# Four layers of a small transformer stack in one program block

### Which function is being tuned?

```
x = x + _layernorm(_L0_attn_ref(_layernorm(x), ...))  # 16 heads of 8, causal in blocks of 128
x = x + _layernorm(_L0_ffn_ref(_layernorm(x), ...))   # SwiGLU: 8 experts, top 2, and a shared one
x = x + _layernorm(_L1_attn_ref(_layernorm(x), ...))  # RWKV: scan over 512 steps in log space, then an FFN
x = x + _layernorm(_L1_ffn_ref(_layernorm(x), ...))   # ReLU: 15 experts, top 3, and a shared one
```

```
router_probs = softmax(x @ router)
topk_probs, topk_idx = top_k(router_probs, TOP_K)
coef = sum(one_hot(topk_idx, E) * topk_probs[..., None], axis=2)
```

### Which lines change?

The four functions no longer open a block. Each returns its five engine programs as functions, and one block runs them one after the other on each engine, with no barrier between the layers. Tiles get addresses from hand-drawn areas of SBUF; tiles of a layer share addresses with tiles of the layers before it, and signals guard the reuse of areas, of banks (which are assigned anew) and of `x`.

- SwiGLU's first router chain, the norms of its first two sequences and the split of its gate and up weights into a high and a low part run at fixed units of the attention's last sequence.
- RWKV's first products on TensorE stand ahead of the experts' last down products; the experts' last norm and addition are interleaved with RWKV's first steps.
- The ReLU router's first chain moves from RWKV's last sequence to the one before it; its constant fills move one further; the split of the second expert weights moves from the start of the ReLU layer into RWKV's end.
- The weight loads for layers three and four, which stood after the attention's last sequence on the SP queue, are issued in its sequences 2 and 3, ahead of the next sequence's maxima.
- The waits on `x_loaded` in the norms and routers, with the register moves ahead of them, are dropped.

The core of the diff, without changes of indentation:

```diff
 def sync(sp):                                   # attention
         ...
         if b == 0:
             sp.wait_ge(constants, constants_count)
             load_next(sp)
+        if b == 2:
+            load_last(sp)
+        if b == 3:
+            load_last_2(sp)
         if b + 1 < SEQS:
             send_max(b + 1, 0)
-    load_last(sp)
 ...
 def gpsimd(pool):                               # attention, unit u of sequence b
+    if b == SEQS - 1 and u == 2:
+        r.norm.take_power(pool, 0)
+    if b == SEQS - 1 and u == 5:
+        r.norm.take_power(pool, 1)
+    if b == SEQS - 1 and u == 7:
+        r.split_x(pool, 0, 0)
+    if b == SEQS - 1 and u == 9:
+        sw.low_bits(pool)
 ...
 def scalar(act):                                # attention
+    if b == SEQS - 1 and u == 3:
+        r.normalize(act, 0, first=True)
+    if b == SEQS - 1 and u == 5:
+        r.move_xT(act, 0, 0)
+    if b == SEQS - 1 and u == 6:
+        sw.high_bits(act)
+    if b == SEQS - 1 and u == 8:
+        r.exponents(act, 0)
+    if b == SEQS - 1 and u == 11:
+        r.normalize(act, 1)
+    if b == SEQS - 1 and u == 13:
+        r.move_coef(act, 0, 0)
 ...
 def tensor(pe):                                 # attention
+    if b == SEQS - 1 and u == 5:
+        r.move_x(pe, 0, first=True)
+    if b == SEQS - 1 and u == 7:
+        r.take_logits(pe, 0)
+    if b == SEQS - 1 and u == 13:
+        r.move_parts(pe, 0)
 ...
 def vector(dve):                                # attention
+    if b == SEQS - 1 and u == 2:
+        r.take_moments(dve, 0)
+        sw.fill(dve)
+    if b == SEQS - 1 and u == 3:
+        r.take_moments(dve, 1)
+    if b == SEQS - 1 and u == 9:
+        r.shift(dve, 0)
+        r.choose(dve, 0)
 ...
 def tensor(pe):                                 # RWKV
     pe.wait_ge(filled, 5)
     project_k(0)
+    before.last_down(pe)
+    pe.wait_ge(before.hidden_done, before.hiddens)
     project_vr(0)
 ...
     def body(b, after=2):
-        move_x1(b)
         if after == 0:
+            r.move_parts(pe, 0)
+        move_x1(b)
+        if after == 1:
             r.move_x(pe, 0, first=True)
         project_gate(b)
-        if after == 0:
+        if after == 1:
             r.take_logits(pe, 0)
         ffn(b)
 ...
 def vector(dve):                                # RWKV
     for n in range(2):
         clip(0, n)
+    before.last_moments(dve)
     first.take_moments(dve, 2)
     recurrence(0)
 ...
 def gpsimd(pool):                               # RWKV
     first.second_power(pool, 1)
+    before.last_power(pool)
     past(0, 0)
     past(0, 1)
+    before.last_add(pool)
 ...
 def scalar(act):                                # RWKV
     for n in range(4):
         exponent(0, n)
+    before.last_apply(act)
     first.move_xT(act, 1)
 ...
+    with nc.Block() as block:
+        @block.tensor
+        def _(pe):
+            at.tensor(pe)
+            experts.tensor(pe)
+            rwkv.tensor(pe)
+            relu.tensor(pe)
 ...
```

More of the change, by code:

```diff
@@ L1 @@
+import math
+from collections import namedtuple
 import numpy as np
@@ new lines, in swiglu_experts_layer, with weighed_by, sync @@
+    gated = sb("gated", [P, 2, TOK])
+    hidden = sb("hidden", [P, DEEP, TOK])
+    weighed = sb("weighed", [P, DEEP, TOK])
+    yn = sb("yn", [P, TILES, C])
+    gate_up = sem("gate_up")
+    tanh_done = sem("tanh_done")
+    gated_done = sem("gated_done")
+    hidden_done = sem("hidden_done")
+    weighed_done = sem("weighed_done")
+    summed = sem("summed")
+    def weighed_by(n):
+        return n // STEPS * PAIRS + n % STEPS
+    def sync(sp):
+        for b in range(SEQS):
+            r.keep(sp, b)
+            for i in range(PAIRS):
+                if b >= 1:
+                    sp.wait_ge(weighed_done, (b - 1) * PAIRS + i + 1)
+                for half in range(2):
+                    sp.dma_start(coefs[half * D:(half + 1) * D, i, :],
+                                 r.kept[b, 2 * i + half:2 * i + half + 1, :].to_broadcast([D, TOK]))\
+                      .then_inc(slot_loaded[i], 16)
@@ new lines, in gpsimd, with add, weigh, body @@
+    def gpsimd(pool):
+        def add(b):
+            pool.wait_ge(yn_done, 4 * b + 4)
+            xs = x[:, bass.ds(4 * b, TILES), :]
+            pool.tensor_tensor(xs, xs, yn[:, :, :], ALU.add).then_inc(x_added, 1)
+        def weigh(b, i):
+            n, m = b * STEPS + i, b * PAIRS + i - 1
+            pool.wait_ge(hidden_done, n + 1)
+            pool.wait_ge(slot_loaded[i - 1], 2 * 16 * (b + 1))
+            if n >= DEEP:
+                pool.wait_ge(summed, n + 1 - DEEP)
+            pool.tensor_tensor(weighed[:, n % DEEP, :], hidden[:, n % DEEP, :], coefs[:, i - 1, :], ALU.mult)\
+                .then_inc(weighed_done, 1)
+        def body(b, p):
+            last = b == SEQS - 1
+            if last:
+                next_front.norm.take_power(pool, 0)
+                next_front.second_power(pool, 0, first=True)
+            weigh(b, 1)
+            if b + 2 < SEQS:
+                r.norm.take_power(pool, b + 2)
+            weigh(b, 2)
+            if last:
+                next_front.norm.take_power(pool, 1)
+            else:
+                r.split_x(pool, b + 1, 1 - p)
+            weigh(b, 3)
+            if b >= 1:
+                norm_out.take_power(pool, b - 1)
+            weigh(b, 4)
+            if b >= 1:
+                add(b - 1)
+        for b in range(SEQS):
+            body(b, b % 2)
+            if b == 0:
+                prepare_pool(pool)
@@ new lines, in last_power, with last_add, scalar, tanh @@
+    def last_power(pool):
+        norm_out.take_power(pool, SEQS - 1)
+    def last_add(pool):
+        pool.wait_ge(yn_done, 4 * SEQS)
+        xs = x[:, bass.ds(4 * (SEQS - 1), TILES), :]
+        pool.tensor_tensor(xs, xs, yn[:, :, :], ALU.add).then_inc(x_added, 1)
+    def scalar(act):
+        def tanh(b, p, i, first):
+            n, s = b * STEPS + i, (p + i) % 2
+            act.wait_ge(gate_up, n + 1)
+            if not first or i >= 2:
+                act.wait_ge(gated_done, n - 1)
+            act.activation(tanh_gate[:, s, :], gate_bank[s][:, :], ACT.Tanh, scale=0.5)\
+               .then_inc(tanh_done, 1)
+        def out_apply(b, p, first=False):
+            if not first:
+                act.wait_ge(x_added, b)
+            norm_out.apply(act, b, lambda t: yn[:, t, :],
+                           lambda t: out_bank[p][:, t * P:(t + 1) * P])
+        def body(b, p):
+            first, last = b == 0, b == SEQS - 1
+            for i in range(STEPS):
+                tanh(b, p, i, first)
+                if not last and i == 0:
+                    r.move_xT(act, b + 1, 1 - p)
+                if not last and i == 2:
+                    r.exponents(act, b + 1)
+                if not last and i == 4:
+                    r.move_coef(act, b + 1, 1 - p)
+                if b + 2 < SEQS and i == 4:
+                    r.normalize(act, b + 2)
+                if last and i == 2:
+                    next_front.apply_x(act, 0)
+                    next_front.scale_xs(act, 0, first=True)
+                if last and i == 3:
+                    act.wait_ge(next_front.weights_loaded, next_front.weights_count)
+                    next_front.move_xT(act, 0)
+                if not first and i == 4:
+                    out_apply(b - 1, 1 - p, b == 1)
+        for b in range(SEQS):
+            body(b, b % 2)
+            if b == 0:
+                prepare_act(act)
@@ new lines, in last_apply, with tensor, gate_and_up, down @@
+    def last_apply(act):
+        act.wait_ge(x_added, SEQS - 1)
+        norm_out.apply(act, SEQS - 1, lambda t: yn[:, t, :], lambda t: out_bank[1][:, t * P:(t + 1) * P])
+    def tensor(pe):
+        def gate_and_up(b, p, i, first):
+            n, s = b * STEPS + i, (p + i) % 2
+            if not first or i >= 2:
+                pe.wait_ge(hidden_done, n - 1)
+            if i == 0:
+                pe.wait_ge(r.x_low_done, b + 1)
+            if first and i == 1:
+                pe.wait_ge(before.exp_done, before.exps)
+            for bank, name in ((gate_bank, "gate"), (up_bank, "up")):
+                if i == 0:
+                    parts = high["shared_" + name], low["shared_" + name]
+                else:
+                    parts = high[name][:, (i - 1) * P:i * P], low[name][:, (i - 1) * P:i * P]
+                mm = r.product(pe, b, p, bank[s][:, :], *parts)
+            mm.then_inc(gate_up, 1)
+        def down(b, p, i, first=False, second=False):
+            if i == 0:
+                pe.wait_ge(hidden_done, b * STEPS + 1)
+                if b < 2:
+                    pe.wait_ge(before.outT_done, 2 * SEQS - 1 + b)
+                if not first and not second:
+                    pe.wait_ge(yn_done, 4 * b - 4)
+            else:
+                pe.wait_ge(weighed_done, b * PAIRS + i)
+            rhs = w["shared_down"][:, :] if i == 0 else w["down"][:, i - 1, :]
+            for t in range(TILES):
```

(207 more changed lines are left out.)

2555 lines of the change are left out of this document (1127 added, 1428 removed).

### What does the profiler show before the change?

The page is one execution under the profiler, slowest core; times in us unless marked ns, Lnnn a source line. Parts: engine busy times, 40 slices in busy tenths (PEclk is TensorE's granted clock), DMA queues, the critical chain, the costliest instruction groups (busy, mean ns, idle before and its releaser), DMA issues. The chain is left out here.

```text
span 875.9 us, 16276 instructions
## 1 busy us (share of the span) xinstructions
PE 697.3 (80%) x5728; PEld 517.6 (59%) x5728; DVE 674.3 (77%) x1802; ACT 474.1 (54%) x939; POOL 464.1 (53%) x487
## 2 busy tenths in 40 slices
PE   2576989889792778888657888788559999999995
PEld 1255766667572667777525555455446777777773
DVE  4565778877774597888667989999758888889874
ACT  4334556555353335443435666666366677776664
POOL 7434555655463456565643444445446565665554
PEclk9788999999996799999868989999679999999998
DMA  5415322333005111211100000000043245435350
GB/s 145 91 31 112 66 50 50 66 76 64 16 6 137 49 50 67 80 50 52 47 1 0 1 0 1 1 0 1 0 135 131 116 176 194 132 129 189 134 193 24
DMA packets 40641, 62.73 MB, mean 72 GB/s; under 512 B 7977, under 2 KB 32185, under 8 KB 37489
## 3 DMA queue, kind: packets, MB, share of 16 engines
q1 hardware_dynamic: 40560, 61.71, 24.5%
HBM read 46.24 MB, written 2.47 MB: 56 GB/s over the span
## 5 line engine op out<-in xcount | busy, mean ns | idle before, releaser
L264 POOL TENSOR_SCALAR_AFFINE_SELECT at_probs<-at_probs 128x512 f32<-128x512 f32 x128 | 81.3, 638 | 103.3 <-ACT at_probs L359 102.2
L1316 POOL TENSOR_TENSOR re_weighed_low<-re_weighed,re_weighed_high 128x512 fp32r<-128x512 f32 x64 | 87.2, 1362 | 81.0 <-ACT re_weighed_high L1380 66.6
L579 DVE TENSOR_REDUCE at_neg_max<-bank 128x4 f32<-128x512 f32 x128 | 86.1, 686 | 54.7 <-PE bank L450 53.8
L359 ACT ACTIVATE at_probs<-bank 128x512 f32<-128x512 f32 x128 | 75.8, 595 | 92.4 <-PE bank L476 92.2
L1503 DVE SCALAR_TENSOR_TENSOR re_weighed<-bank,b,re_coefs 128x512 f32<-128x512 f32 x120 | 87.8, 744 | 15.6 <-PE bank L863 14.8
L1380 ACT ACTIVATE re_weighed_high<-re_weighed 128x512 fp32r<-128x512 f32 x128 | 77.7, 627 | 15.3 <-DVE re_weighed L1503 12.3
L1013 POOL TENSOR_TENSOR sw_weighed<-sw_hidden,sw_coefs 128x512 f32<-128x512 f32 x32 | 41.2, 1287 | 53.7 <-DVE sw_hidden L1171 53.6
L1375 ACT ACTIVATE re_weighed<-re_weighed 128x512 f32<-128x512 f32 x64 | 40.3, 630 | 44.9 <-DVE re_weighed L1503 44.9
L861 PE MATMUL bank<-rer_x_high,high_w 128*128 128x512 f32 x128 | 56.6, 442 | 9.0 <-PEq L1730 9.0
L445 PE MATMUL bank<-at_mask,ident_bf 128*128 128x512 bf16 x128 | 51.4, 401 | 11.8 <-DVE at_neg_max L579 8.0
L1312 DVE SCALAR_TENSOR_TENSOR re_weighed_low<-re_weighed,re_weighed_high 128x512 fp32r<-128x512 f32 x64 | 59.4, 928 | 0.0
(11 more groups left out here) (298 smaller groups left out, 1970.2 us busy)
## 6 DMA issues: line engine op xcount, KB each, us to landing
re_coefs<-rer_coefs_kept SPq DMA_DIRECT2D x24, 1280.0 KB, 6.6
sw_coefs<-swr_coefs_kept SPq DMA_DIRECT2D x64, 128.0 KB, 3.0
at_q_rows<-at_q SPq DMA_DIRECT2D x48, 128.0 KB
at_k_rows<-at_k SPq DMA_DIRECT2D x48, 128.0 KB
out<-x_tokens SPq DMA_DIRECT2D x8, 256.0 KB, 2.5
w<-in_L_ffn_eW SPq DMA_DIRECT2D x2, 960.0 KB
at_q_rows<-at_max_partsT SPq DMA_DIRECT2D x48, 8.0 KB, 2.3
x_tokens<-in_L_attn_x SPq DMA_DIRECT2D x1, 256.0 KB, 2.7
```

The source lines that it names most:

```text
L264: pool.affine_select(out=slot, in_=slot, compare_op=ALU.is_ge, fill=0.0, base=0, pattern=[[0, GROUP], [1, P]], channel_multiplier=-1)\
L359: act.activation(probs[:, n % PROBS, :], key_bank[u % 2][:, :], ACT.Exp, scale=SCALE)\
L579: dve.tensor_reduce(neg_max[:, t, g * GROUP:(g + 1) * GROUP], score_bank[u % 2][:, :].rearrange("p (j k) -> p j k", k=P), AX.X, ALU.max, n ...
L1316: low = engine.tensor_tensor(weighed_low[:, s, :], weighed[:, i % HIDDEN, :], weighed_high[:, s, :].bitcast(FP32), ALU.subtract)
```

### What were the times without the change?

| | |
|---|---|
| median time | 877.34 us (877.3 to 877.97) |
| the profiled execution: its own time | 877.67 us |
| its span in the profile | 875.9 us |
| busy: PE, DVE, ACT, POOL | 697.3, 674.3, 474.1, 464.1 us |
| PE busy in 270 to 295 us (first boundary) | 8.05 of 25 us |
| PE busy in 430 to 440 us (second boundary) | 2.07 of 10 us |
| PE busy in 640 to 650 us (third boundary) | 2.15 of 10 us |
| granted clock of TensorE, mean | 0.919 |

### What was expected?

It took the kernel to lose time at three layer boundaries, where every engine waits for the old layer's last chain, then the new layer's first. Sum: -18 + 4 - 9.5 - 6 + 3 + 8 = -18.5 us, so 858.5 us, range 848 to 869.

### Faster or slower?

New time over old: 1.005, so close to no change.

The changed kernel takes 883.86 us (median of 20 executions, 878.38 to 887.62) against 878.42 us before (median of 20, 877.15 to 880.64). The ratio of the two sets of runs is 1.005, with a 95% interval of 1.0034 to 1.0067 (the medians alone give 1.006): half a per cent slower. The profiled execution took 880.19 us and is one of the shorter ones, so the two traces differ by 2.6 us of span where the medians differ by 5.4.

The account below looks back on a forecast made before the run.

Parts of the forecast that it names:

- two weight loads ahead of the maxima: Attention, queue sending the maxima: two more loads of about 10 us each, partly hidden, cost an estimated 8 us.
- router work in the attention's last sequence: Attention's last sequence: some 7 us on ScalarE and GpSimd, more on VectorE, fall on a sequence with gaps; 4 us charged.
- first boundary, normalization to tanh: Attention to experts: ScalarE's first tanh can follow the last normalization almost at once, about 18 us less.
- second boundary, to RWKV's first numerator scan: Experts to RWKV: k products run once VectorE is free, so the first scan starts near 434.5, 9.5 us less.
- router steps in RWKV's sequence 6: RWKV's next-to-last sequence: router steps moved into an earlier, VectorE-heavy sequence cost 3 us.
- third boundary: RWKV to ReLU layer: wait from last normalization to first high part, weight split and TensorE's restart go, 6 us less.
- What I named as the way to a slower kernel: Loads fully exposed (20 us), moved router work stalling attention and scan sequences one for one (20 us): about 884 us; slower 0.05.

### Why was the prediction wrong?

The main cause of the slowdown: three of the pieces that the change moves were put ahead of urgent work in queues that run in order, and the waits that this makes, about 30 us, eat up what the missing barriers give. Moving only those three pieces within their queues took the kernel from 883.86 to 854.14 us, 3% under the kernel before.

I forecast 858.5 us from gains of 33.5 us and costs of 15 us (18.5 us off 877.34 is 858.8; the sum has a slip of 0.3 us). Of the gains that I named 28.7 us came, and 5.9 that I had not named; the three costs that I named were 36.7 us. The step that failed is the sizing of those costs. Term by term, in the two traces:

| step of the prediction | forecast | in the traces |
|---|---|---|
| two weight loads ahead of the maxima | +8 | +14.8 |
| router work in the attention's last sequence | +4 | +10.3 |
| first boundary, normalization to tanh | -18 | -18.1 |
| second boundary, to RWKV's first numerator scan (to the first scan, as forecast: -10.8) | -9.5 | -8.6 |
| router steps in RWKV's sequence 6 | +3 | +11.6 |
| third boundary | -6 | -2.0 |
| stretches not named (two layers' inner sequences) | 0 | -5.9 |
| the rest | 0 | +0.6 |

- **The loads.** I took two weight loads of about 10 us each, on the queue that sends the attention's maxima, to be hidden for the larger part, 8 us of 20 left. They hold the queue for 10.7 and 13.9 us, the maxima of the next sequence wait behind the whole load, and 14.8 us were lost. TensorE's waits for them rose from 6.1 to 19.1 us, and after the two long ones (4.94 and 7.08 us) TensorE ran for a while at the lower granted clock (0.50). The loads alone, put into the kernel before, made it 1.1 to 2.0% slower; with the same loads on the same queue, but each behind the first half of the maxima, the changed kernel took 868.53 us, and with the loads at the attention's end 868.12. So it is the place in the queue and not the traffic: these two runs can't be told apart. I sized the cost by what part of the issue time I thought hidden, where I should have asked when the next maxima were due.
- **The router work in the attention.** I charged the first router chain of the SwiGLU layer, moved into the attention's last sequence, by its busy time against the gaps of each engine. Its place decided instead: the causal masks that GpSimd lays on the attention's probabilities, for which TensorE waits, stood behind a router power that waited for VectorE, and behind the low parts of four weights, 3.3 us (282.97 to 286.31). With the router's first moments earlier on VectorE and the low parts behind the last mask the kernel took 875.94 us, and 3.7 us of the 10.3 were left.
- **The router steps in RWKV.** The same: the ReLU router's exponents stood on ScalarE between the first square and the second of RWKV's next-to-last sequence, and waited 7.70 us there for a shift that VectorE could not reach before its scan's end and the reciprocal behind it. With that one instruction behind the squares the kernel took 874.85 us, and 4.7 us of the 11.6 were left. The Trainium skill, page "TensorE: Matmul & The Clock Gate", section "Architectural detail: the array is 16× 32×32, not 1× 128×128", says that ScalarE's and VectorE's instruction queues are strictly first in, first out. The trace agrees: ScalarE stood idle for those 7.70 us, and its next ReLU ran at once (617.43) when the exponents were done; with the exponents later in the queue that ReLU followed the first square at once (613.22). That what was left of these two costs, 3.7 and 4.7 us, lies near the 4 and 3 that I had charged is no support for how I sized them: I had charged busy time, and traces of the same code differ by up to 1.8 us in one stretch.
- **The second boundary.** The first scan came 10.8 us sooner after the last expert product, 1.3 more than forecast, but 2.3 us were lost again before the first numerator scan; why was not tested.
- **The third boundary.** I forecast 6 us less there. The barrier, the weight split and the wait of the first high part behind the normalization went, 4.6 us from the normalization's end to the first high part, but a new wait of 2.9 us came ahead of the normalization, again by a moved piece ahead of an urgent one; it is told in the last section. It was read from the traces and not taken out alone, so its share is argued, not shown.
- **What I named as the way to a slower kernel** was in part this one: loads fully exposed, and router work that stalls the sequences one for one, 884 us in all. I gave it a chance of 0.05, by the engines' busy shares and not by what stands behind each moved piece in its queue. That its sum ends next to the measured 883.86 us is partly luck: the loads cost 14.8 us in the traces and not 20, and the router work cost 21.9 by the waits at its place, not one for one by its length.
- **Not explained:** the 5.9 us gained inside the SwiGLU and RWKV layers were only partly read; in each of the two stretches traces of the same code differ by up to 1.8 us. ScalarE's longest wait for a gate product in the SwiGLU layer's second sequence fell from 7.51 to 2.18 us; why was not tested. Nor was it found why single executions of the changed kernel spread over 9.2 us where those of the kernel before spread over 3.5 beside it (6.1 in a later set of seven). Those up to 881.4 us show a mean granted clock of 0.920 to 0.922 and those above 0.910 to 0.919. So part of the 5.4 us between the medians goes with a lower clock, whose cause is open.

### What carries over to other kernels?

Work moved into a busy stretch is not priced by its length or by the engine's idle share, but by the wait in front of it and by what stands behind it in the same queue: find for each moved instruction when its operand is ready and which urgent instruction comes next. A load or a router step that costs 10 us ahead of the critical item can cost little or nothing a few instructions later, so take away barriers first, and then place each piece behind the item that others wait for. When a large change ends near zero, follow one instruction per stage through both traces: the gains and the losses show up separately.

### What did the runs show of the hardware?

At the third boundary of the changed kernel, from RWKV to the ReLU layer, a VectorE instruction on 128x4 elements took 3.06 us, where the same instruction took 0.17 us before. The timeline of the changed kernel, then of the kernel before:

```profile
647.61 4.98 POOL L933 TENSOR_TENSOR re_low_w<-w,re_high_w 128x2048 fp32r<-128x2048 f32 x1
...
649.55 3.06 DVE L68 TENSOR_SCALAR rk_norm_var_eps<-rk_norm_moments 128x4 f32<-128x4 f32 x1
652.52 0.16 DVE L100 TENSOR_SCALAR rk_norm_minus_mean<-rk_norm_moments 128x4 f32<-128x4 f32 x1
...
652.76 1.02 POOL L109 TENSOR_TENSOR rk_norm_rstd<-rk_norm_var_eps,minus_half 128x4 f32<-128x4 f32 x1 [0.17 <-DVE rk_norm_minus_mean L100]
```

```profile
645.67 0.17 DVE L50 TENSOR_SCALAR rk_norm_var_eps<-rk_norm_moments 128x4 f32<-128x4 f32 x1
```

It ends as GpSimd's 4.98 us subtraction of the weights' low parts ends (652.59). The Trainium skill, page "SBUF — State Buffer", section "Who interferes with whom", says that VectorE and GpSimd share a pair of SBUF ports, that a `tensor_scalar` of VectorE can take it, and that whoever comes second is blocked for the other's whole instruction. The trace agrees: the VectorE instruction, a `tensor_scalar`, starts second and ends with the other, and the same thing shows in the attention, where it took 1.17 us beside a GpSimd instruction that ended with it. The profile books the blocked time as busy time of VectorE, so it shows only as a long mean, not as a wait.

The layer's last normalization comes about 2.9 us later than its moments would allow (an estimate: with 0.17 us for the long instruction VectorE would have been done at about 649.8, and the power starts at 652.76). But VectorE's long instruction is not what it hangs on. The change put the subtraction directly ahead of the normalization's power in GpSimd's own queue, so the power could not start before 652.59 however fast VectorE was, and it started 0.17 us after that. It is a fourth piece ahead of an urgent one; in the kernel with the three other pieces moved it still stands there, and the VectorE instruction takes 3.07 us.

The issue of a DMA can itself take long: the load of the shared expert's first weights, issued right behind one of 960 KB, kept the issuing engine for 7.38 us, where most of the loads' issues took 0.43 to 0.48 us. In the kernel before, where the same two loads stood behind the attention's last maxima, the same issue took 2.63 us; what makes the difference was not tested.
